# A perceiver kernel: the preparation of the context attention as a pipeline over row tiles

**Trace summary.** How to read it: one execution, slowest core, us unless ns; L and a number is a source line. 1 busy time by engine, 2 the same in 40 slices (tenths; PEclk the granted TensorE clock), 3 DMA queues, 4 the chain that set the end, 5 groups by cost and what they waited for, 6 DMA issues and landing times. The chain is left out here.

```text
span 3626.6 us, 89113 instructions
## 1 busy us (share of the span) xinstructions
PE 3129.7 (86%) x35666; PEld 1968.8 (54%) x35666; DVE 2661.5 (73%) x4021; ACT 2211.5 (61%) x3934; POOL 2010.6 (55%) x2427
## 2 busy tenths in 40 slices
PE   5699999999999769789953589999999999958749
PEld 2355665665665547667741346566566556535425
DVE  5588888888889545657755488988988988828652
ACT  1377887887887644346631268788788788743231
POOL 4366776776776633322224457677677677643100
PEclk8899999999999989689986799999999999969869
DMA  2201010001000030159954200000000010030100
GB/s 84 77 30 31 21 31 32 21 31 31 21 31 21 2 111 2 46 187 304 301 188 148 67 29 31 23 30 31 23 30 27 25 32 21 11 91 1 63 31 23
DMA packets 98491, 212.28 MB, mean 59 GB/s; under 512 B 35925, under 2 KB 44885, under 8 KB 91946
## 3 DMA queue, kind: packets, MB, share of 16 engines
q1 hardware_dynamic: 89386, 181.46, 15.1%
q0 software_dynamic: 8704, 25.19, 2.5%
HBM read 174.06 MB, written 32.56 MB: 57 GB/s over the span
## 5 line engine op out<-in xcount | busy, mean ns | idle before, releaser
L265 POOL TENSOR_TENSOR a_elo<-a_e 128x1024 f16<-128x1024 f32 (+1 forms) x448 | 905.8, 2022 | 168.3 <-ACT a_e L337 167.4
L480 PE MATMUL a_ps_k<-l_wk,a_yh 128*128 128x512 f16 (+1 forms) x1664 | 568.2, 382 | 32.8 <-DVE a_yl L364 28.8
L480 PE MATMUL a_ps_v<-l_wv,a_yh 128*128 128x512 f16 (+1 forms) x1664 | 566.6, 381 | 18.8 <-DVE a_v L392 18.8
L335 ACT ACTIVATE a_e<-a_ps_t 128x1024 f32<-128x1024 f32 (+1 forms) x448 | 430.0, 960 | 127.5 <-PE a_ps_t L548 121.0
L403 DVE TENSOR_REDUCE a_mx<-a_ps_m 128x2 f32<-128x1024 f32 x384 | 466.7, 1215 | 12.7 <-PE a_ps_m L518 12.5
L246 POOL TENSOR_TENSOR a_khat<-a_kc,a_rstd 128x512 f32<-128x512 f32 (+1 forms) x416 | 444.1, 1074 | 16.5 <-PE a_ps_kt L501 6.0
L337 ACT ACTIVATE a_e<-a_ps_t 128x1024 f16<-128x1024 f32 (+1 forms) x448 | 429.1, 958 | 0.8 <-PE a_ps_o L575 0.8
L571 PE MATMUL a_ps_o<-a_v,a_e 128*128 128x65 f16 (+1 forms) x3328 | 356.0, 194 | 20.6 <-POOL a_elo L265 20.6
L364 DVE TENSOR_TENSOR a_yl<-a_y,a_yh 128x256 f16<-128x256 f32 (+1 forms) x416 | 351.4, 845 | 18.6 <-ACT a_yh L293 18.4
L548 PE MATMUL a_ps_t<-a_qb,a_kh 64*128 64x128 f16 x6656 | 338.4, 220 | 19.4 <-ACT a_e L337 14.4
L573 PE MATMUL a_ps_o<-a_v,a_e 128*128 128x64 f16 (+1 forms) x3328 | 354.7, 195 | 0.0
(11 more groups left out here) (342 smaller groups left out, 6586.7 us busy)
## 6 DMA issues: line engine op xcount, KB each, us to landing
f_e_w<-in_m_w SPq DMA_DIRECT2D x32, 1024.0 KB, 8.2
a_y<-in_ctx SPq DMA_DIRECT2D x32, 817.0 KB, 5.0
a_y<-in_ctx SPq DMA_DIRECT2D x32, 768.0 KB, 4.6
f_e_w<-in_m_w SPq DMA_DIRECT2D x32, 512.0 KB, 4.7
eo_dram<-f_e_eo SPq DMA_DIRECT2D x32, 512.0 KB, 5.6
f_raw<-in_f_w SPq DMA_DIRECT2D x2, 2730.0 KB, 12.3
qs_dram<-p_qc SPq DMA_DIRECT2D x32, 128.0 KB, 2.4
dca_dram<-p_xs SPq DMA_DIRECT2D x16, 256.0 KB, 2.4
```

The lines of the kernel that those rows point to most:

```text
L265: pool.tensor_tensor(elo[0:r, t, :, 0:w], e32[0:r, t, :, 0:w], e16[0:r, t, :, 0:w], ALU.subtract)\
L335: act.activation(e32[0:r, t, :, 0:w], ps_t[0:r, :, 0:w], ACT.Exp)
L480: m = pe.matmul(out[0:r, :], part[:, t, c, 0:r], w[:, wpart, c, :], start=(c == 0 and a == 0), stop=(c == KC - 1 and a == 2))
```

**Timings so far.**

| | us or share |
|---|---|
| median of three runs | 3627.36 |
| the profiled execution, its own time | 3628.43 |
| its span in the profile | 3626.6 |
| mean granted clock of TensorE | 0.93 |
| busy: PE, DVE, ACT, POOL | 86%, 73%, 61%, 55% |
| preparation, layer 0: from 4.80 to 137.9 | 133.1 |
| experts' sum: from 1871 to 1940 | 69 |
| preparation, layer 1: from 1940 to 2071 | 131 |

**Reference program.**

```python
q = _ln((x @ Wq + bq).reshape(b, s1, H, HD), qn_w, qn_b)           # x is the layer-normed input
kv_dca = (y_dca @ Wkv_dca + bkv_dca).reshape(b, DCA, 2, H, HD)     # the last 16 rows of the context
k_dca, v_dca = _ln(kv_dca[:, :, 0], kn_dca_w, kn_dca_b), kv_dca[:, :, 1]
ctx_dca = _attn(qT, k_dca.transpose(0, 2, 1, 3), v_dca.transpose(0, 2, 1, 3))
ctx = ctx + DCA_WEIGHT * ctx_dca                                   # ctx: attention over the other 1585 rows
...
out_slots = eo[sorted_eid, pos]                                    # the experts' outputs of layer 0
routed = jnp.zeros_like(x).at[tok].add(out_slots * flat_w[order][:, None])
out = residual + (routed + shared).reshape(B, S, Hd)
```

**Change tried.** The preparation becomes one loop over slots s, in which each engine works on several tiles at different steps: projection of tile s, head norm and transposes of tile s-1, scores of tile s-2, outputs of tile s-3. PSUM banks belong to steps and no longer to tiles. The inverse root of the head norm is Ln and Exp on ScalarE and a Newton step of four VectorE operations in place of POW on GpSimd. Layer norm is applied on ScalarE, and copies out of PSUM, the key blocks and half of the weights' splitting go there too. The mixing matrix takes in the key weight, so that the query's multiply-add becomes a copy. x stays in SBUF for the whole kernel. The stage of the experts' sum is gone: layer 1's preparation gathers and adds tile by tile in the same slots. The diff is cut to its core.

```diff
-def prepare_context_attention(nc, env, raw, x_src, qs_dram, vd_dram, dca_dram, wk, wv, bk32):
+def prepare_context_attention(nc, env, raw, x_src, routed, qs_dram, vd_dram, dca_dram, wk, wv, bk32):
...
-        bank = [ctx.enter_context(nc.psum_tensor(f"{pre}bank{u}", [P, 512], F32)) for u in ways]
+        ps_tr1, ps_tr2, ps_u, ps_ds, ps_pt, ps_do = [ps(k) for k in ("ps_tr1", "ps_tr2", "ps_u", "ps_ds", "ps_pt", "ps_do")]
+        ps_q = [ps(f"ps_q{k}") for k in two]
+        ps_dv, ps_dk = [ps_u, ps_ds], [ps_pt, ps_do]
...
+        xn = [sb(f"xn{k}", [P, D]) for k in two]
...
+        q0 = [sb(f"q0{k}", [P, D]) for k in three]
...
+        od = [sb(f"od{k}", [P, D]) for k in three]
+        spare = env.ob[:, :, :].rearrange("p b n -> p (b n)").rearrange("p (u k n) -> p u k n", u=2, k=TOPK)
+        got = [spare[:, 0], spare[:, 1], sb("got2", [P, TOPK, D])] if routed else None
+        x = env.x
...
+                def gather(u):
+                    if u >= 3:
+                        pool.wait_ge(g["add_done"], TOPK * (u - 2))
+                    for k in range(TOPK):
+                        pool.indirect_dma_start(got[u % 3][:, k, :], None, routed["eo"],
+                                                bass.IndirectOffsetOnAxis(ap=routed["cidx"][:, u, k:k + 1], axis=0),
+                                                bounds_check=SLOTS - 1, oob_is_err=False).then_inc(g[f"got_in{u % 3}"], 16)
...
+                def root(u, n):
+
+                    pool.wait_ge(g["aggr"], u + n)
+                    pool.tensor_tensor(va[:, u:u + n], mv[:, u:u + n, 1], eps[:, u:u + n], ALU.add).then_inc(g["va_ok"], n)
+                    pool.wait_ge(g["va_ok"], u + n)
+                    pool.tensor_tensor(rs[:, u:u + n], va[:, u:u + n], half[:, u:u + n], ALU.pow).then_inc(g["rstd"], n)
...
+                def q_hat(u):
+                    pool.wait_ge(g["rh_done"], u + 1)
+                    if u >= 2:
+                        pool.wait_ge(g["tr2"], u - 1)
+                    pool.tensor_tensor(heads(hat[u % 2][:, :]), heads(qc[u % 2][:, :]),
+                                       rh[u % 2][:, :].unsqueeze(2).broadcast_to([P, H, HD]), ALU.mult).then_inc(g["hat_done"], 1)
...
+                if routed:
+                    gather(0)
+                    gather(1)
+                    zero(0)
+                    root(0, 1)
+                    gather(2)
+                    zero(1)
+                    root(1, 1)
+                    zero(2)
+                    gather(3)
+                    zero(3)
+                    root(2, 1)
+                    q_hat(0)
+                    dca_hat(0)
+                    dca_hat(1)
+                    for u in range(1, TT):
+                        if u + 3 < TT:
+                            gather(u + 3)
+                        if u + 2 < TT:
+                            root(u + 2, 1)
+                        q_hat(u)
...
+                def arrive(u):
+
+                    if routed:
+                        dve.wait_ge(g[f"got_in{u % 3}"], 16 * TOPK * (u // 3) + 16 * TOPK)
+                        for k in range(TOPK):
+                            if k:
+                                dve.wait_ge(g["add_done"], TOPK * u + k)
+                            dve.scalar_tensor_tensor(out=x[:, u, :], in0=got[u % 3][:, k, :],
+                                                     scalar=routed["wts"][:, u, k:k + 1], in1=x[:, u, :], op0=ALU.mult,
+                                                     op1=ALU.add).then_inc(g["add_done"], 1)
+                        dve.wait_ge(g["add_done"], TOPK * u + TOPK)
+                    else:
+                        dve.wait_ge(g[f"x_in{u}"], 16)
+                    dve.bn_stats(stats[:, u, :], x[:, u, :]).then_inc(g["stat"], 1)
...
+                def q_root(u):
+
+                    k = u % 2
+                    dve.wait_ge(g["r0_done"], u + 1)
+                    dve.tensor_tensor(na[k][:, :], r0[k][:, :], r0[k][:, :], ALU.mult).then_inc(g["na_done"], 1)
+                    dve.wait_ge(g["na_done"], u + 1)
+                    dve.scalar_tensor_tensor(out=nb_[k][:, :], in0=var[k][:, :], scalar=HEAD_EPS, in1=na[k][:, :],
+                                             op0=ALU.add, op1=ALU.mult).then_inc(g["nb_done"], 1)
+                    dve.wait_ge(g["nb_done"], u + 1)
+                    dve.tensor_scalar(nb_[k][:, :], nb_[k][:, :], -0.5, 1.5, ALU.mult, ALU.add).then_inc(g["nc_done"], 1)
+                    dve.wait_ge(g["nc_done"], u + 1)
+                    if u >= 2:
+                        dve.wait_ge(g["hat_done"], u - 1)
+                    dve.tensor_tensor(rh[k][:, :], nb_[k][:, :], r0[k][:, :], ALU.mult).then_inc(g["rh_done"], 1)
...
+                for s in range(TT + 2):
+                    if routed and 2 <= s + 2 < TT:
+                        shift(s + 2, 1)
+                    if not routed and s == 0:
+                        shift(3, 5)
+                    if s < TT:
+                        q_centred(s)
+                    if s >= 2:
+                        spans(s - 2)
+                    if s < TT:
+                        q_var(s)
+                    if s == 0:
+                        dca_keys(0)
+                        dca_keys(1)
+                    if s < TT:
+                        q_root(s)
+                    if s == 0:
+                        dca_var(0)
+                        dca_var(1)
+                        dca_root()
+                    if s >= 2:
+                        shares(s - 2)
+                    if routed and s + 3 < TT:
+                        arrive(s + 3)
+                        moments(s + 3)
+                    if s == 3:
+                        centre_wk()
+                    if s == 5:
+                        low_k()
+                    if s == 6:
+                        low_v()
...
+                def normal(u):
+                    act.wait_ge(g["nm_ok"], u + 1)
+                    if u >= 2:
+                        act.wait_ge(g["tr1"], u - 1)
+                    act.activation(xn[u % 2][:, :], x[:, u, :], ACT.Identity, bias=nm[:, u:u + 1], scale=rs[:, u:u + 1])\
+                        .then_inc(g["xn_done"], 1)
...
+                for s in range(TT + 3):
+                    if 1 <= s <= TT:
+                        query(s - 1)
+                    if s + 2 < TT:
+                        normal(s + 2)
+                    if s >= 3:
+                        p_turned(s - 3)
+                    if s < TT:
+                        square(s)
+                    if 2 <= s < TT + 2:
+                        power(s - 2)
+                    if s + 2 < TT:
+                        turned(s + 2)
+                    if s < TT:
+                        guess(s)
+                    if s == 0:
+                        dca_values(0)
+                        dca_values(1)
+                    if s == 0:
+                        dca_square(0)
+                        dca_square(1)
+                        dca_guess()
+                    if s == 1:
+                        dca_turned(0)
+                        dca_turned(1)
+                    if 1 <= s <= TT:
+                        query0(s - 1)
+                    if s == 1:
+                        dca_blocks(0)
+                        dca_blocks(1)
+                    if s >= 3:
+                        result(s - 3)
...
+                turn_x(0)
+                turn_x(1)
+                for s in range(TT + 3):
+                    if s < TT:
+                        project(s)
+                    if 1 <= s < TT:
+                        turn_hat(s - 1)
+                    if s >= 3:
+                        turn_p(s - 3)
+                    if s + 2 < TT:
+                        turn_x(s + 2)
+                    if s == 0:
+                        pe.wait_ge(g["yd_in"], 16)
+                        pe.wait_ge(g["dw_in"], 16)
+                        for t in two:
+                            dca_product(t, ps_dv[t], slice(H, 2 * H), g["dv_proj"])
+                        pe.wait_ge(g["cen"], 4)
+                        for t in two:
+                            dca_product(t, ps_dk[t], slice(0, H), g["dk_proj"])
+                    if s == 1:
+                        for t in two:
+                            pe.wait_ge(g["dhat_done"], t + 1)
+                            transpose4(dhat[t], ps_dk[t], g["dtr"])
+                    if 2 <= s < TT + 2:
+                        scores(s - 2)
+                    if s == TT:
+                        turn_hat(s - 1)
+                    if 1 <= s <= TT:
+                        mixed(s - 1)
+                    if s >= 3:
+                        outputs(s - 3)
...
-                def load_x(n):
-                    sp.dma_start(x[:, n, :], x_src[n]).then_inc(g[f"x_in{n}"], 16)
+                def load_dca(n):
...
-        with ExitStack() as ctx:
-            pre = env.prefix + "c_"
...
```

(175 more changed lines are left out.)

496 lines of the change are left out of this document (233 added, 263 removed).

**Outcome.** The edit saved 1.5% of the run time.

Four runs after the change took 3566.73 to 3575.18 us, with a median of 3571.98 us; the kernel before had a median of 3627.51 us in the same comparison. The ratio is 0.9845, with a 95% interval of 0.9828 to 0.9862: 55.5 us faster. The profiled execution is the fastest of the four (3566.73 us, span 3565.0), so its span is 61.6 us shorter than that of before.

A forecast was written before the change was run, and what follows sets the result against it. The preparations were taken to be bound by the order by kinds of work, not by any engine. Gains of 22 (layer 0), 67 (layer 1 with the experts' sum) and 2 (x) gave 91 us, so 3536 us, between 3502 and 3572.

The forecast's parts named there:

- What bounds the stage: In both layers' preparations no engine sets the time, the order by kinds of work does; afterwards TensorE leads in layer 0.
- Layer 0: Layer 0's preparation: first full slot at 27 us, seven more take 66, draining 18; 111 us instead of 133, gaining 22.
- Layer 1: Experts' sum and layer 1's preparation: 33 us start, four slots of 12, three of 9.5, 18 drain; 67 us saved.
- x kept on chip: Self attention need not load x, which saves 2 us more.
- The way to the other side: Preparation slots: cross-engine waits in full, TensorE at lower clock, 22 us each; stages about 221, kernel 3741; slower: chance 0.03.

**Why the prediction was right on the sign and short in layer 1.**

The kernel was 55.5 us faster (3571.98 us) where 91 us (3536 us) were forecast. The time stands at the very end of the range of 3502 to 3572 us; the four runs spread over 8 us, so that it fell inside is luck. In the profiled executions the stages that the change touches gained 70.6 us; 9.7 us were lost in layer 0's context attention, whose code is unchanged, which leaves 61.6 us. The medians show 6 us less, as the profiled execution after the change was the fastest of its four. Of the 35.5 us missing from the forecast 27 are layer 1's.

**What bounds the stage: right.** The prediction said that no engine set the preparation's time, but the order by kinds of work. The pipeline over tiles took the preparation from 133.1 to 108.2 us in layer 0. With x still summed in a stage of its own, it took 108.2 us in layer 1 too, against 130.6 before, with the same 376 matmuls (74 us busy before, 76 here). That is the main cause of the gain: 25 and 22 us. The same pipeline also does more of its work on ScalarE (50 us busy instead of 27) and less on VectorE (60 instead of 72), and no run took that apart from the overlap. Overlap and the new head-norm root share one gain: the root alone, in the old order, shortened the preparations by 15.7 and 17.6 us and the kernel by 24 us, and POW put back into the pipeline cost 3.5 us in layer 0 and 0.3 in layer 1. In the old order GpSimd's 4.3 us a tile held up every engine; in slots of 7 to 10 us they are mostly beside TensorE's work.

**Layer 0: right.** 111 us for the stage and a gain of 22 were forecast, 108.2 and 25.0 came. The first full slot began 27.7 us into the stage (27 forecast), seven slots took 62 (66), and draining 19 (18).

**Layer 1: the step that failed.** Forecast were 33 us of start, four slots of 12 and three of 9.5, 18 of drain, and 67 us saved. It became 47.6, 61.2, 26.9 and 19.5 us, and 40.3 us were saved. So the shortfall of 27 is 14.6 in the start and 13.2 in the four fused slots; the later slots and the drain were right within 2 us.
- The slot was priced as a loop of gathers, root, VectorE, ScalarE and back, 12 us. That loop is there, but three things stand in it that were not priced. TensorE's order puts the transposes of the tile whose layer norm is done in the slot ahead of the scores, and VectorE's order puts the scores' maxima ahead of the head norm's variance: in three of the four slots the variance started 2.3 to 2.6 us after its squares were ready. The slot of 13.9 us would be 11.6 without these 2.3, an estimate from its rows. The first slot, of 16.1 us, has no scores yet; there the scaling of the two context tiles kept GpSimd from the gathers for 4.7 us. In the fourth, of 15.6 us, 3.9 us of VectorE's weight work held the layer norm's shift back by 1.7. These shares are read from the trace; no run took them apart.
- That the order and not the amount of work set the stage was shown by a kernel in which a slot holds the layer norm of the tile nearer to hand, in the same places: nothing was left out, and layer 1's stretch took 143.0 us instead of 159.8, the kernel 3546.7 us. With the gathers of tiles 3 to 7 left out (these tiles add the rows of tiles 0 to 2 again) it fell by only 6.5 us, to 153.3.
- In the start the third tile was summed only from 1887.2, 32 us into the stage: its gathers were issued after the first tile was summed, and VectorE's weight work stood ahead of its adds. Its transposes stood in TensorE's order ahead of the products of the context rows. Those began at 1893.8, 39 us into the stage, and the keys made from them stood in VectorE's order ahead of the first head norm's root. The kernel with the nearer tile began its second projection 40.4 us into the stage instead of 47.6.
- TensorE also worked more slowly between its waits: at a granted clock of 0.74 its 376 matmuls were busy for 86.5 us, in layer 0 at 0.93 for 75.9. The traces show this; what it adds to the stage's time no run took apart.

**x kept on chip: about right.** 2 us were forecast. Self attention and the experts of layer 0 took 585.3 and 582.9 us in the two traces with the loads, and 578.5 to 581.8 us in the seven without them: some 4 us. In layer 1 nothing is to be seen.

**The fusion itself.** Its worth was never priced apart from the pipeline. It is 14 us of the 65.7 that the sum takes alone: 173.9 us with the sum apart, 159.8 fused. The other 26 of layer 1's 40 us are the pipeline's 22 and some 4 of the sum's stage, which took 69.5 us before with its stores of x.

**The way to the other side** (waits in full and TensorE at its lower clock throughout, 22 us a slot) did not come about, but its two parts both showed in layer 1's fused slots, at 14 to 16 us.

**What to carry to other kernels.**

When work of another tile is woven into a loop, write down for each engine what stands ahead of each instruction, and follow the handovers once round the slot: the slot is as long as that loop, even if, as here, no engine is busy for more than 61% of it. A tile whose inputs arrive in a slot should be used a slot later; moving its work to the end of the slot instead may only put it ahead of something else. And two remedies for one wait do not add: price each with the other in place.

**What the runs showed of the hardware.**

- After many of its waits TensorE came back at half its pace. Behind waits of 3.9 and 4.8 us four transposes took 1.12 us instead of 0.60 and a mixed query 2.08 instead of 1.12, and in other slots eight projection matmuls took 5.4 to 6.1 us instead of 3.7. Behind waits of 3.4 and 4.3 us the transposes still took 0.66 us, and it was the matmuls after them that were slow (a mixed query 2.08 us; four context-row products 3.35 instead of 1.88). Over layer 1's fused stage the granted clock was 0.74, between its two levels of 1.2 and 2.4 GHz, over layer 0's slots 0.97. The Trainium skill's "TensorE: Matmul & The Clock Gate", section "What's actually happening", describes a gate that goes by how busy TensorE has been; this trace agrees, as far as the rows tell (0.62 in the start, where it was busy for 16.5 of 47.6 us, 0.75 in the fused slots, 36.5 of 61.2, and 0.94 in the three dense ones, 23.4 of 26.9).
- VectorE and GpSimd were both slower in two places where they ran at the same time: the four adds of a tile took 4.4 us instead of 3.1 while GpSimd scaled two context tiles, in 2.9 us instead of the 2.05 that it took where the adds came later, and 3.8 us beside a head scaling of 1.5 us instead of 1.05. No run took this apart.
- An unchanged stage of 1150 us differed by 10 us between executions. A gain of that size in the whole kernel's time has to be looked for in the stage it should come from.
